# Row penalties loaded by one broadcast transfer, and blank slots of 174 rows instead of 192

## What was changed

The four loads of `rows` in a run (one for each head, issued in the run's first four quads) become one, issued in its first quad, whose source is read four times by a leading dimension of stride 0. The semaphore's count follows. The blank slots are rounded up to 2 rows instead of 32 for each of the 18 transfers: 174 rows from 87 partitions instead of 192 rows from 96, and `d_in` has 3,132 rows instead of 3,456 (3,129 are used).

```diff
-BLANK = -(-(TRASH + 1) // (32 * BLANKS)) * 32
+BLANK = -(-(TRASH + 1) // (2 * BLANKS)) * 2
...
             def load_rows(q):
-                p, h = q.slot // RUN, q.at
-                if h == 0 and q.since(2 * RUN):
+                p = q.slot // RUN
+                if q.since(2 * RUN):
 
                     sp.wait_ge(s["tops"], q.run - 1)
                     settle(sp, m)
                 subs = bass.ds(q.run * SUBS_RUN, SUBS_RUN)
-                sp.dma_start(rows[h * SUBS_RUN:(h + 1) * SUBS_RUN, p, :], m.d_rows[subs, :]).then_inc(s["rows"][p], 16)
+                sp.dma_start(rows[:, p, :], m.d_rows[subs, :].unsqueeze(0).to_broadcast([HEADS, SUBS_RUN, ROWS])).then_inc(s["rows"][p], 16)
...
-                    if q.at < HEADS:
+                    if q.at == 0:
                         load_rows(q)
...
-                dve.wait_ge(s["rows"][p], (o.turn + 1) * 16 * HEADS)
+                dve.wait_ge(s["rows"][p], (o.turn + 1) * 16)
```

## The program it belongs to

```python
xl = (x @ W_l).reshape(N, HEADS, HEAD_DIM)      # 4 heads of 64
xr = (x @ W_r).reshape(N, HEADS, HEAD_DIM)
e = xl[src] + xr[dst]
e = jnp.where(e >= 0, e, 0.2 * e)
score = jnp.einsum('ehd,hd->eh', e, att)
m = jax.ops.segment_max(score, dst, num_segments=N)
ex = jnp.exp(score - m[dst])
denom = jax.ops.segment_sum(ex, dst, num_segments=N)
alpha = ex / (denom[dst] + SM_EPS)
agg = jax.ops.segment_sum(alpha[:, :, None] * xl[src], dst, num_segments=N)
...
buf = jnp.zeros((E, C, D)).at[idx, pos_safe].set(x, mode='drop')   # the experts' slots, zero where no token falls
```

## Baseline

| | |
|---|---|
| time, median of 3 | 1346.82 us (1340.18 to 1346.91) |
| profiled execution | 1350.36 us, span 1348.6 us |
| mean granted TensorE clock | 0.933 |
| busy: PE, DVE, ACT, POOL | 1118.6, 1083.4, 836.7, 817.9 us |
| DMA queue q1 (SyncE's), q0 (GpSimd's), of 16 engines' time | 35.0%, 29.8% |
| bytes moved | 238.14 MB, mean 177 GB/s |

### Profiler output for the unedited kernel

The page is one execution under the profiler, slowest core; times in us unless marked ns, Lnnn a source line. Parts: engine busy times, 40 slices in busy tenths (PEclk is TensorE's granted clock), DMA queues, the critical chain, the costliest instruction groups (busy, mean ns, idle before and its releaser), DMA issues. The chain is left out here.

```text
span 1348.6 us, 25059 instructions
## 1 busy us (share of the span) xinstructions
PE 1118.6 (83%) x5659; PEld 828.4 (61%) x5659; DVE 1083.4 (80%) x2307; ACT 836.7 (62%) x3252; POOL 817.9 (61%) x849
## 2 busy tenths in 40 slices
PE   6969798898988888988888888888866563999994
PEld 4538576676766666766667666666745452565652
DVE  7758999999998998999999999989974982053535
ACT  3421487888787897787897788888854321323230
POOL 6527577777777777777777777777733634022133
PEclk9979899999999999999999999999979665999997
DMA  7556578888888877788888778888702344336320
GB/s 198 152 175 180 144 203 221 211 199 218 205 216 216 211 210 202 209 219 214 213 211 212 202 219 216 214 242 243 187 30 76 113 155 152 104 97 179 97 85 16
DMA packets 169375, 238.14 MB, mean 177 GB/s; under 512 B 41666, under 2 KB 135571, under 8 KB 169284
## 3 DMA queue, kind: packets, MB, share of 16 engines
q1 hardware_dynamic: 125188, 130.89, 35.0%
q0 software_dynamic: 41216, 103.67, 29.8%
q10 hardware_dynamic: 2880, 2.66, 0.6%
HBM read 189.57 MB, written 49.58 MB: 177 GB/s over the span
## 5 line engine op out<-in xcount | busy, mean ns | idle before, releaser
L1513 ACT ACTIVATE e_prod<-gathered_rows,e_prod 128x64 f32<-128x64 f32 x2728 | 670.4, 334 | 5.7
L1084 POOL DMA_INDIRECT gathered_rows<-d_xl,e_idx x576 | 548.2, 952 | 194.7 <-issue 154.1
L1458 PE MATMUL bank<-e_prod,e_selt 128*128 128x260 f32 x1408 | 360.0, 401 | 33.8 <-ACT e_prod L1513 26.0
L1458 PEld LDWEIGHTS bank<-e_prod,e_selt 128*128 128x128 f32 x1408 | 271.2, 198 | 92.3 <-ACT e_prod L1513 30.8
L1404 PE MATMUL bank<-e_xr,e_sel 128*128 128x256 bf16 x2112 | 293.2, 276 | 8.7 <-DVE e_sel L1150 8.7
L1409 PE MATMUL bank<-gathered_rows,ident 128*128 128x256 f32 x704 | 226.3, 404 | 79.7 <-DMA gathered_rows<-d_xl,e_idx 73.3
L1404 PEld LDWEIGHTS bank<-e_xr,e_sel 128*128 128x128 bf16 x2112 | 206.1, 99 | 74.8 <-issue 12.3
L1175 DVE TENSOR_REDUCE e_score<-e_edge 128x16 f32<-128x1024 f32 x176 | 212.4, 1207 | 0.3
L1409 PEld LDWEIGHTS bank<-gathered_rows,ident 128*128 128x128 f32 x704 | 109.3, 196 | 106.3 <-DMA gathered_rows<-d_xl,e_idx 94.0
L1158 DVE TENSOR_TENSOR e_edge<-bank,gathered_rows 128x512 f32<-128x512 f32 x176 | 119.0, 676 | 32.7 <-PE bank L1409 32.5
L1084 POOL DMA_INDIRECT gathered_rows<-d_xl,src_cols x112 | 106.3, 949 | 59.3 <-issue 29.9
(11 more groups left out here) (315 smaller groups left out, 1109.2 us busy)
## 6 DMA issues: line engine op xcount, KB each, us to landing
e_xr<-d_xr SPq DMA_DIRECT2D x176, 192.0 KB
d_hist<-e_acc SPq DMA_DIRECT2D x176, 130.0 KB
e_drow<-d_rel SPq DMA_DIRECT2D x176, 128.0 KB
w_rows<-in_L_ffn_w_dram SPq DMA_DIRECT2D x16, 1024.0 KB, 7.1
gathered_rows<-d_xl,e_idx POOLq DMA_INDIRECT x576, 4.4
d_in<-lambda_w SPq DMA_DIRECT2D x18, 387.0 KB
e_rows<-d_rows SPq DMA_DIRECT2D x88, 48.1 KB
x_rows<-in_x_dram SPq DMA_DIRECT2D x8, 512.0 KB, 4.9
```

The lines of the kernel that those rows point to most:

```text
L1084: pool.indirect_dma_start(xl[:, q.slot * G + g, :], None, m.d_xl, bass.IndirectOffsetOnAxis(ap=column, axis=0)).then_inc(gathered[q.slot], 16)
L1458: last = pe.matmul(ps_agg[b], selt[:, b, g, :], flat(prod[:, b, g, :, :]), start=(g == 0), stop=(g == G - 1))
L1513: last = act.activation(prod[:, b, g, h, 0:HEAD], xl[:, q.slot * G + g, h * HEAD:h * HEAD + HEAD], ACT.Copy, scale=prod[:, b, g, h, HEAD:H ...
```

## A guess before measuring

The prediction took VectorE to bound the edge stage. From 6.6 us of extra engine work per run it put 3 to 4 us of stall on 18 runs, 60 us over about 1346 us: 1403 us, range 1350 to 1470.

## Measured

The edit cost 4.0% of the run time.

| | before | after |
|---|---|---|
| time, median | 1346.87 us | 1400.09 us (1391.41 to 1409.87) |
| ratio | | 1.0398, 95% interval 1.0366 to 1.0430 |
| span of the profiled execution | 1348.6 us | 1402.8 us |
| mean granted TensorE clock | 0.933 | 0.920 |
| bytes moved | 238.14 MB | 237.47 MB |

What follows compares the result with a forecast made beforehand.

Steps and rivals of the forecast that it cites:

- The two transfers are dealt over engines only as far as their outermost sizes divide: 4 and 3: Edge stage, row load and blanking transfer: served by 4 and 3 DMA engines, where all 16 served before.
- The prediction's evidence, a DMA share of 0.90 to 0.92 under loads of 98 rows: Trace before the change: 98-row loads stayed at 0.90 to 0.92, full-shape traffic reached 1.01 to 1.05; called weak support.
- A blanking transfer occupies its engines for 5.5 us instead of 1.1: Each blanking run: 359 KB, 120 KB on each of three engines instead of 25, at some 22 GB/s: 5.5 us, not 1.1.
- the 4.4 forecast: Each blanking transfer: the forecast difference in us between 5.5 us on its engines after the change and 1.1 before.
- The load of `rows` on four engines adds to it, a third of the extra work: Each run's row load: 49 KB on each of four engines instead of 12, at 16 GB/s: 3.0 us instead of 0.8.
- the forecast's 6.6 us: Lowest engines, per run: extra work of both transfers together, where 7.7 us of a 40.5 us run were free.
- Late would be the loads behind the transfer of zeros in SyncE's own queue, as well as the gathers: Behind a burst: loads of xr and relative rows in the same queue, and gathers beside it, land some us late.
- VectorE bounds the stage: Edge stage: VectorE bounds the kernel, 677 of 720 us busy, with DMA engines at 0.81 and TensorE waiting for rows.
- 3 to 4 us lost for each of 18 transfers of zeros: Edge stage: 3 to 4 us of stall on each of the 18 runs that blank, 60 us in all.
- Against it: fewer issues and less data: SyncE's queue: 66 issues of 0.38 us less, and 36 KB less per blanking transfer; alone that saves nothing.

## Looking back

### Why the prediction was right, and where steps of it failed

It forecast 1403 us, 4% slower, and 1400.09 us (ratio 1.0398, 1.0366 to 1.0430) was measured. **The cause is the transfer that writes zeros to the blank slots from 87 partitions: it is served by three DMA engines instead of 16 and takes 7.5 us instead of 2.5, and TensorE waits for gathered rows behind it, in the midst of a run's maxima.** With the same 174 rows written by two transfers, of 80 and of 7 partitions, and all else of the change kept, the kernel took 1347.54 us (ratio 1.0005, 0.9989 to 1.0022). With 91 partitions, as odd but divisible by 13, it took 1348.02 us; with 89, a prime, 1442.31 us.

- *The two transfers are dealt over engines only as far as their outermost sizes divide: 4 and 3.* Right. The packets of SyncE's queue fell by 1878 = 1320 reports of engines less for the load of `rows`, 234 less for the blanking transfer, and 324 rows. The prediction's evidence, a DMA share of 0.90 to 0.92 under loads of 98 rows, fits the rule (no other data moved in those microseconds, 98 would be dealt over 14 engines, and 14/16 of the 1.01 to 1.05 seen elsewhere is 0.88 to 0.92), but 14 engines say little of three or four. The count of small packets was the sharp reading.
- *A blanking transfer occupies its engines for 5.5 us instead of 1.1.* Too low on both sides: 7.46 and 2.53 us from first to last packet. Other transfers on the same engines are the likely reason. The difference, 4.9 us, was near the 4.4 forecast, in part by luck, as both terms were too low.
- *The load of `rows` on four engines adds to it, a third of the extra work.* This step failed: 2.2 of the forecast's 6.6 us. Alone, with the zeros written from 96 partitions as before, the one load took 4.0 us as a burst and cost nothing (1346.13 us, ratio 0.9996, 0.9973 to 1.0020). A sum of added busy time overstates it. Two things differ from the blanking transfer, and no run parts them: the burst is shorter (4.0 for 7.5 us), and it comes some 20 us ahead of the run's maxima, while the zeros are written just as they begin. Beside the 87 partitions the one load even eased the loss (1.040 against 1.052 with the four loads as before; with the four issued in the run's first quad 1.054). Why is open: the place is ruled out, the number of issues and the four engines aren't told apart.
- *Late would be the loads behind the transfer of zeros in SyncE's own queue, as well as the gathers.* Half right. With three engines only the gathers were late where it counted: TensorE waited 94.2 us for them from 300 to 900 us instead of 63.2, and VectorE never waited for `xr`. Only with 89 partitions, where one engine carries the transfer for 18.6 us, did VectorE wait 8 us a time for SyncE's loads.
- *VectorE bounds the stage.* This step failed too, as far as the traces tell. VectorE is busy 94%, 38.1 of a run's 40.5 us, but GpSimd is tighter: 32 gathers at 0.95 + 0.30 us are 40.0. That is why a wait of TensorE isn't made good later: a late gather holds TensorE in the midst of the maxima (15.7 us instead of 10.9 behind the transfer looked at), ScalarE's products come later (5.93 us of wait), the places in the ring of gathered rows come free later, and GpSimd stands (4.15 us). It can't run faster than 1.25 us a gather and loses that time for good: its waits for a free place grew from 40.9 to 95.7 us between 160 and 900 us, and it issued 43 gathers fewer, 54 us of its pace. That this loop carries the loss is read from the traces (the kernels at 1346 to 1348 us show 39 to 48 us of that wait, those at 1400 us and more 96 to 131); no run made GpSimd faster to test it.
- *3 to 4 us lost for each of 18 transfers of zeros.* 54.1 / 18 = 3.0 us measured: right in size, but with a share for the load of `rows` that it doesn't have. The 3 to 4 us were not worked out from the engines' load, and the path to them was another; that the time came within 3 us of the forecast is luck, the direction isn't.
- TensorE's clock has a part in the same stall: behind a wait of 4.12 us it worked 5 us at a granted 0.51, and the mean from 160 to 880 us fell from 0.98 to 0.94. What that adds was not separated.
- *Against it: fewer issues and less data.* They bought nothing measurable, as forecast: 66 issues of SyncE less, alone, give 0.9996, and 48 issues and 0.67 MB less, with the zeros written by 80 and 7 partitions, give 1.0005.

### What to carry to other kernels

Before a transfer's shape is trimmed, look at its outermost size on both sides: 96 to 87 partitions cut its bytes by 9% and tripled the transfer's time. If a count must be ragged, split off the rest (80 + 7) or round to a size with a large divisor up to 16 (91 = 7 x 13). The Trainium skill puts it as advice in "DMA: Bandwidth & Descriptors", section "Rules for kernel authors": an outermost size that is a multiple of 16, and no leading broadcast dimension of a few copies; the 87 partitions bear it out, while the leading broadcast of 4 copies did narrow the load to four engines but cost nothing here. Look, too, at when such a burst comes: here the costly one fell on the microseconds in which TensorE serves the run's maxima. And find the pace of each issuing engine with its gaps, not by its busy share alone: GpSimd showed 61% busy (74% from 160 to 880 us) and was the engine with the least slack, 40.0 of 40.5 us.

### What was unexpected of the hardware

The loss doesn't follow the length of a burst on few engines. 4.0 us on four engines cost nothing, 7.5 us on three cost 3.0 us of a run, and 18.6 us on one engine, 11 us longer again, only (1440.0 - 1348.6) / 18 = 5.1 us. The first came at another place in the run than the two others, so these runs show no threshold of length. In the last, with 89 partitions, TensorE hardly waited any more for the gathers, which are in another queue (1.4 us between 160 and 900 us), while VectorE waited for the loads behind the burst in the same queue (127.5 us). And the issue time on SyncE doesn't follow size: 0.67 us for 96 partitions (0.72 beside the one load of `rows`), 0.94 for 87 (0.90 with the four loads), 1.00 for 91, 0.81 for 89. The 91 partitions show that the longer issue has no effect on the time (1348.02 us, ratio 1.0004).
